# Query halves written 128 partitions wide and placed as score operands by six DMAs

## The edit

A unit of queries is written by one ScalarE operation into `qh` and one VectorE operation into `ql`, both with 128 partitions. Six DMAs per tile, issued by SyncE between the first and the second bias row of the tile, once the last low half is written, copy the even and the odd heads from `qh` and `ql` into `qa` and `qb`. TensorE waits for all six. The next tile's first writes to `qh` and `ql` wait for the DMAs that read them.

```diff
+        qh = sb("qh", [P, H // 2, B, P], F16)
+        ql = sb("ql", [P, H // 2, B, P], F16)
...
+            def place_queries(t):
+
+                eng.wait_ge(unit_free, number[t, "q", UQ - 1] + 1)
+                for odd in range(2):
+                    half = slice(DH * odd, DH * odd + DH)
+                    eng.dma_start(qa[0:DH, t % 2, odd::2, :, :], qh[half, :, :, :]).then_inc(q_in[0], 16)
+                    eng.dma_start(qa[DH:P, t % 2, odd::2, :, :], ql[half, :, :, :]).then_inc(q_in[1], 16)
+                    eng.dma_start(qb[0:DH, t % 2, odd::2, :, :], qh[half, :, :, :]).then_inc(q_in[2], 16)
...
             for t in range(QT):
-                for k in range(2):
-                    load_bias(t, 0, k)
+                load_bias(t, 0, 0)
+                place_queries(t)
+                load_bias(t, 0, 1)
...
             def queries_ready(t):
 
-                eng.wait_ge(qb_in, 16 * (t + 1))
+                for i in range(3):
+                    eng.wait_ge(q_in[i], 32 * (t + 1))
                 eng.wait_ge(unit_free, number[t, "k", 0] + 1)
...
-                if kind == "k":
-
-                    eng.wait_ge(unit_high, number[t, "q", UQ - 1] + 1)
-                    eng.dma_start(qb[0:DH, t % 2, :, :, :], qa[0:DH, t % 2, :, :, :]).then_inc(qb_in, 16)
+                if kind == "q" and i == 0 and t > 0:
+                    eng.wait_ge(q_in[0], 32 * t)
+                    eng.wait_ge(q_in[2], 32 * t)
...
                 elif kind == "q":
-                    for odd in range(2):
-                        ins = high(qa[0:DH, t % 2, 2 * i + odd, :, :],
-                                   src[DH * odd:DH * odd + DH, 0:B * P].rearrange("p (b q) -> p b q", b=B))
+                    ins = high(qh[:, i, :, :], src[:, 0:B * P].rearrange("p (b q) -> p b q", b=B))
...
                 elif kind == "q":
-                    for odd in range(2):
-                        ins = low(qa[DH:P, t % 2, 2 * i + odd, :, :],
-                                  src[DH * odd:DH * odd + DH, 0:B * P].rearrange("p (b q) -> p b q", b=B),
-                                  qa[0:DH, t % 2, 2 * i + odd, :, :])
+                    if i == 0 and t > 0:
+                        eng.wait_ge(q_in[1], 32 * t)
+                    ins = low(ql[:, i, :, :], src[:, 0:B * P].rearrange("p (b q) -> p b q", b=B), qh[:, i, :, :])
```

More of the change, by code:

```diff
@@ L152, in cond_attention @@
         yn_ready = sem("yn_ready")
-        qb_in = sem("qb_in")
+        q_in = [sem(f"q_in{i}") for i in range(3)]
         unit_full = sem("unit_full")
```

## The program it belongs to

```python
xn = layernorm(x, g_in)
q = (xn @ Wq).reshape(b, n, H, DH).transpose(0, 2, 1, 3) * scale
kv = xn @ Wkv
k, v = (kv[..., :DH], kv[..., DH:])          # one head, shared by all
k = concat([null_k, k]); v = concat([null_v, v])
sim = einsum('bhid,bjd->bhij', q, k) + concat([null_bias, attn_bias])
sim = where(causal or masked, -max, sim)
attn = softmax(sim)
out = einsum('bhij,bjd->bhid', attn, v).transpose(0, 2, 1, 3).reshape(b, n, INNER) @ Wo
return x + layernorm(out, g_out)
```

## Baseline

| | |
|---|---|
| timed runs | 2054.49, 2059.78, 2060.59 us (median 2059.78) |
| span of the profiled execution | 2058.2 us |
| mean granted TensorE clock | 0.977 |
| TensorE busy | 1873.7 us (91%) |
| VectorE busy | 1791.7 us (87%) |
| ScalarE busy | 1534.4 us (75%) |
| GpSimd busy | 464.5 us (23%) |
| DMA | 184.31 MB, 54365 packets, mean 90 GB/s |

### Profiler output for the unedited kernel

The page is one execution under the profiler, slowest core; times in us unless marked ns, Lnnn a source line. Parts: engine busy times, 40 slices in busy tenths (PEclk is TensorE's granted clock), DMA queues, the critical chain, the costliest instruction groups (busy, mean ns, idle before and its releaser), DMA issues. The chain is left out here.

```text
span 2058.2 us, 67281 instructions
## 1 busy us (share of the span) xinstructions
PE 1873.7 (91%) x24000; PEld 1517.3 (74%) x24000; DVE 1791.7 (87%) x4608; ACT 1534.4 (75%) x3597; POOL 464.5 (23%) x879
## 2 busy tenths in 40 slices
PE   1478989899999989999999999999999999999997
PEld 0367767777787777877878778777877877787776
DVE  6577787888888979899899899899899899989995
ACT  1376676767777768788798797788788778878874
POOL 3043452322232213122112122112112112101213
PEclk9679999999999999999999999999999999999998
DMA  3022322232232222222222322322222222322220
GB/s 119 21 55 72 92 92 69 80 91 91 88 102 87 93 68 91 92 93 103 95 95 96 97 94 98 104 94 95 91 103 96 86 108 96 108 83 104 103 104 32
DMA packets 54365, 184.31 MB, mean 90 GB/s; under 512 B 5857, under 2 KB 12513, under 8 KB 51042
## 3 DMA queue, kind: packets, MB, share of 16 engines
q1 hardware_dynamic: 52112, 172.25, 24.9%
q10 hardware_dynamic: 2002, 8.73, 2.1%
HBM read 164.18 MB, written 8.39 MB: 84 GB/s over the span
## 5 line engine op out<-in xcount | busy, mean ns | idle before, releaser
L714 ACT ACTIVATE pth<-tp 128x512 f16<-128x512 f32 (+3 forms) x1280 | 674.5, 532 | 146.9 <-PE tp L637 136.7
L866 DVE SCALAR_TENSOR_TENSOR ptl<-tp,pth 128x512 f16<-128x512 f32 (+3 forms) x1280 | 773.4, 605 | 8.4 <-ACT pth L714 7.4
L637 PE MATMUL tp<-ident,ps 128*128 128x128 f32 x4352 | 726.9, 283 | 17.5 <-ACT ps L758 14.1
L758 ACT ACTIVATE ps<-ps,rowmin 128x1024 f32<-128x1024 f32 (+7 forms) x768 | 687.8, 896 | 25.3 <-DVE rowmin L1068 25.3
L654 PE MATMUL op<-v,pth 128*128 128x64 f16 x4352 | 517.6, 193 | 12.9 <-DVE ptl L866 12.5
L658 PE MATMUL op<-v,ptl 128*128 128x64 f16 x4352 | 514.4, 193 | 0.0
L656 PE MATMUL op<-v,pth 128*128 128x64 f16 x4352 | 513.5, 193 | 0.0
L624 PE MATMUL sp<-k,qa 128*128 128x512 f16 (+3 forms) x1280 | 452.2, 353 | 63.2 <-DVE rowmin L1068 55.1
L637 PEld LDWEIGHTS tp<-ident,ps 128*128 128x128 f32 x4352 | 477.6, 142 | 37.8 <-ACT ps L758 15.7
L1068 DVE CUSTOM_DVE_ANT_0 ps<-sp,bs,rowmin 128x512 f32<-128x512 f32 (+3 forms) x768 | 492.8, 642 | 5.3 <-PE sp L626 1.5
L654 PEld LDWEIGHTS op<-v,pth 128*128 128x128 f16 x4352 | 406.8, 99 | 121.3 <-DVE ptl L866 16.8
(11 more groups left out here) (117 smaller groups left out, 2327.1 us busy)
## 6 DMA issues: line engine op xcount, KB each, us to landing
bs<-in_fside_16xSxS SPq DMA_DIRECT2D x16, 1024.0 KB, 4.8
bs<-in_fside_16xSxS SPq DMA_DIRECT2D x16, 960.0 KB, 4.6
bs<-in_fside_16xSxS SPq DMA_DIRECT2D x16, 896.0 KB, 4.4
bs<-in_fside_16xSxS SPq DMA_DIRECT2D x16, 832.0 KB, 4.3
bs<-in_fside_16xSxS SPq DMA_DIRECT2D x16, 768.0 KB, 4.2
bs<-in_fside_16xSxS SPq DMA_DIRECT2D x16, 704.0 KB, 4.0
bs<-in_fside_16xSxS SPq DMA_DIRECT2D x16, 640.0 KB, 3.9
bs<-in_fside_16xSxS SPq DMA_DIRECT2D x16, 576.0 KB, 4.0
```

The lines of the kernel that those rows point to most:

```text
L637: ins = nc.tensor.transpose(tp[:, slot_of(t, it, f), i * P:(i + 1) * P], ps[:, j % 4, kb * P:(kb + 1) * P], ident[:, :])
L714: return nc.scalar.activation(dst, src, ACT.Copy, scale=scale)
L758: nc.scalar.activation(ps[:, j % 4, a:e], ps[:, j % 4, a:e], ACT.Exp, bias=rowmin[:, j, G - 1:G], scale=-1.0, accum_out=rsum[:, t % 2, c, ...
L866: return nc.vector.scalar_tensor_tensor(out=dst, in0=src, scalar=scale, in1=hi_half, op0=ALU.mult, op1=ALU.subtract)
```

## Expected

The prediction took TensorE to set the pace where the change acts. Its terms, 6 + 12 + 8 - 3 = +23 us, less a little recovered from backlog, gave 2080 us, range 2060 to 2096.

## On the chip

Run time went up by 2.8%.

The kernel with the change takes 2116.36 us (2114.82 to 2119.96), the kernel before 2060.19 us in the same comparison. The ratio is 1.0281, with a 95% interval of 1.0264 to 1.0299: 56 us slower. The profiled execution spans 2115.9 us against 2058.2.

The account below looks back on a forecast made before the run.

Parts of the forecast that it names:

- Half of VectorE's and ScalarE's query work would bring back only 3 us: Query stretches: 48.5 us of ScalarE copies and 54 us of VectorE subtractions go, but TensorE sets the pace; some 3 us back.
- The six transfers would take 9.7 us, the small pieces adding little: Before each tile's first scores: 1.5 MB lands in about 9.7 us by slope; 512 byte pieces should not add much.
- The first tile would lose 6 us, the next four 12 us: First tile exposes 9.7 + 0.9 - 4.4, 6 us; four later stalls of 3 to 4.5 us, some 12 after overlap.
- The ninth tile would lose 8 us: Sync queue reaches the ninth tile's placement only after the eighth's last bias addition, as bias slots change: 8 us.
- All other tiles would hide it: Remaining tiles have more steps between the last query and the scores, so they hide the placement; no loss was summed.
- The other way out, VectorE as the pace: VectorE's queue paces query stretches through score buffers; a quarter of its 54 us returns, placements hide: 2048 us; faster given 0.11.

## Review

### Why the prediction was wrong

The forecast was 2080 us, between 2060 and 2096; the kernel takes 2116.36. The direction and the kind of loss were right, its size was not: 56 us in place of 20.

**The main cause.** The first scores of each tile wait for six DMAs that together copy 1.5 MB, and in most tiles these end later than TensorE has other work for. TensorE stands idle ahead of the first score of a tile for 58.9 us in all, against 4.9 us before: 54 us more, where the kernel is 56 us slower. (The match is partly chance: its other waits fell by 9 us and its busy time grew by 12.8.) Two parts make up nearly all of it. SyncE's queue reaches the DMAs late in the last eight tiles: issued ahead of the tile's first bias row and otherwise unchanged, the kernel takes 2083.0 us, and no stall is left in those tiles. The rest is the length behind the last low half: with that order, the heads laid out so that a transfer writes one run per partition, and half of the queries carried earlier, it takes 2061.65 us, 0.13% (0.04 to 0.23) over the kernel before, with 8.8 us of stalls.

**Half of VectorE's and ScalarE's query work would bring back only 3 us.** Right. VectorE does 53.6 us and ScalarE 49.8 us less, since an operation of VectorE over 128 partitions takes 425 ns and one over 64 took 423, and one of ScalarE 383 and 379. With the wide operations alone and the placement left out, the kernel takes 2057.09 us, 0.9992 of the time before with an interval that reaches 1.0001. These stretches are TensorE's: in the one with the last queries of the sixteenth tile it was busy for 36.80 of 37.00 us.

**The six transfers would take 9.7 us, the small pieces adding little.** Mis-sized. They take 11.3 us to the first score in the first tiles and up to 14.9 behind a large bias row. In the first tiles 9.7 us are what they take with runs of 4 KB, at 202 GB/s; in pieces of 512 bytes the rate is near 170 GB/s. That the slope gave the same 9.7 is chance: it came from other transfers, and for 1,536 KB it gives 9.9. The estimate had taken the time of 512 byte pieces from bias loads of a quiet stretch, 26 ns each, and not for copies between 64 partitions and 64. Whole runs alone take the kernel from 2116.4 to 2088.2 us, 28 us less, of which 19 are shorter stalls. So 1.6 us per placement were not small where most boundaries were just short.

**The first tile would lose 6 us, the next four 12 us.** Right in kind and nearly in size: 6.1 and 14.7 us. The sizes agree partly by luck. At the first tile the sum (9.7 + 0.9 - 4.4) would be 7.8 with the measured 11.3, and the last low half happened to be done 1.7 us sooner, at 66.9 us in place of 68.6. For the tiles behind it the prediction left about 5 us between the low half and the first score in front of the third tile; there are 7.0, since the transfer's issue at 187.7 came 0.96 us after the last low half and not 0.9 before it. The room and the length were both too short, and these errors offset each other. The second tile alone lost 6.5 us, over the 3 to 4.5 given, as TensorE had waited there even before.

**The ninth tile would lose 8 us.** The mechanism was right: the number of bias slots changes, and the queue waits for the last bias addition of the tile before. It lost 14.2 us, with TensorE idle for 13.95. The term was mis-sized: the transfers took 13.3 us behind a bias row of 576 KB in place of 9.7, which is 3.6 of the 6.2 us missing. What the 8 us were added up from the prediction does not say, so the rest stays open.

**All other tiles would hide it.** This is the step that failed, and the largest part of the miss: 24 of the 36 us by which the measured delay of the first scores (59 us) is over the 23 that the prediction had summed. The ninth tile has 6.2 of them and the second to fifth 2.7; the rest is the gain of 3 us that was taken off. The step counted the steps between the last query and the next tile's first score, and took the transfers to be issued at the last low half. But in the tenth to sixteenth tile their place in SyncE's queue is behind a bias row whose slot VectorE frees 5.5 to 8.6 us later. Then 13.4 to 14.9 us of transfers follow, where TensorE had work for 14.6 to 21.2 us after the last low half in all. These seven tiles lost 22.0 us, and the sixth to eighth another 2.0. With the transfers issued ahead of the first bias row, the seven lost nothing.

**The other way out, VectorE as the pace.** Did not happen: with the wide operations alone the kernel took 2057.09 us, and a quarter of VectorE's 54 us would have shown as some 13.

What stays open is what the transfers cost where nobody waits for them. With scores that read zeros, the old 512 KB transfer kept and the six sent to a copy that is never read, the kernel took 2097.15 us, 38 over the kernel before; with the six issued behind four bias rows of the tile it took 2072.26 us, still 14 over. So 25 of the 38 us came from the place in the queue, where bias rows stand behind them: VectorE waited 44.4 us for bias rows in the early tiles, against 32.5 with the later place and 26.4 in the kernel before. The 14 us were not taken apart, and both kernels move 8.4 MB more than the change. In the change itself no such cost shows: VectorE's wait for bias rows there is 24.9 us, and with the second bias row ahead of the transfers in the first eight tiles the time stays at 2115.48 us.

### What to carry to other kernels

Halving the operations of an engine that is 87% busy bought nothing, because in that very stretch another engine was busy for 99% of the time (36.80 of 37.00 us); read the stretch, not the page. Work moved to a DMA queue takes that queue's order with it: before placing a transfer between others, find what the entry ahead of it waits for, and put whatever the bottleneck needs first ahead of entries that may wait. And a placement that everything waits for is priced by the bytes behind its last producer, so start the finished part early: carrying the first half of the queries ahead turned 2075.61 into 2061.65 us with no byte less.

### What the runs showed of the hardware

Copies within the on-chip memory that span 64 partitions run at 202 GB/s with six of them in flight, though the loads from HBM in the first 20 us reach 400 GB/s. Written in pieces of 512 bytes they fall to about 170 GB/s, and issuing them holds SyncE's queue: at the first tile the first two take 0.7 and 0.6 us and the other four 1.1 to 1.6, 7.1 us for the six. Transfers of 128 KB in runs of 2 KB take 0.5 to 0.6 us each in most tiles. Copies issued from ScalarE's and SyncE's queue at the same time slowed each other: with a 512 KB copy beside them, the six landed 13.1 to 14.2 us after the first issue at the first five tiles, and 10.7 to 12.0 without it; that copy took 5.9 to 6.1 us at the third to fifth, and 4.3 to 4.7 in the kernel before.

A stall can leave a lower clock behind it. TensorE had stood for 13.95 us ahead of the first score of the ninth tile. In the 5.76 us behind that score the granted clock is at its lower level (0.50, 1.2 of 2.4 GHz) though TensorE is busy throughout, and over the 45 us behind it the mean is 0.90. In the kernel before it is 0.96 in the same stretch, with no stall ahead of the score. Windows of the change and then of the kernel before (PE, PEld, DVE, ACT, POOL busy, then the clock, the DMA share and GB/s):

```profile
784.64:790.40 5.76, 5.76 (x51) 4.53 (x52) 3.10 (x9) 1.37 (x3) 2.96 (x5) 0.50 0.23 84
785.00:830.00 45.00, 41.92 (x534) 32.22 (x533) 40.22 (x115) 34.14 (x88) 11.44 (x22) 0.90 0.21 75
```

```profile
747.00:792.00 45.00, 38.49 (x514) 29.45 (x510) 39.41 (x112) 34.56 (x88) 12.11 (x25) 0.96 0.30 105
```

What the lower clock is worth was not measured by itself; it is part of the 57.7 us by which the spans differ.
